# Nine warm-up products, a sixth x buffer, rewritten engine lists, and the weight blocks on GpSimd's queue

## The diff under test

- The warm-up (products of ones ahead of the bias product) has 9 products in the place of 7.
- The x chunks have 6 raw buffers in the place of 5 (with 6 for their low parts); `condw_rep` moves to the place of `y_b` to make room. A load of chunk n waits for the convolution of chunk n - 6.
- The four 1 MB weight blocks and the four residual loads of `res00` leave SyncE's queue. GpSimd issues them: B11 once x chunk 4 has landed, B21 once the second side weights have, `res00` once B11 has, B12 and B22 once B21 has.
- TensorE's list changes between `product2(1)` and `side(6)`: `convolve(9)` stands ahead of `side(3)`, and chunks 11 to 13 each stand one block of work earlier.
- The lists of ScalarE and VectorE are rewritten: the same operations but for their order (the list of `take_g` is split in two calls). Their first parts are shown.

```diff
--- before.py
+++ after.py
@@ -50,7 +50,7 @@
 HALF = HID // 2
 COND_COLS = IMAGES + CHANNELS + GROUPS
 
-X_RAW = 5
+X_RAW = 6
 X_HI = 3
 Y_TILES = 4
 CONV_BANKS = 4
@@ -58,7 +58,7 @@
 UNSEEDED = 1
 SIDE_PIECES = 2
 SIDE_STEPS = KSTEPS // SIDE_PIECES
-WARM_UP = 7
+WARM_UP = 9
 GATE_TILES = 4
 GATE_BATCHES = TILES // GATE_TILES
 
@@ -110,7 +110,8 @@
         b_hi = sb("b_hi", [P, 2, HSTEPS, BANK], F32R)
         b_lo = sb("b_lo", [P, 2, HSTEPS, BANK], F32R)
         side_sb = sb("side_sb", [P, TILES, SIDE])
-        with nc.sbuf_tensor("y_b", [P, BANK], F32) as y_b:
+        with nc.sbuf_tensor("y_b", [P, BANK], F32) as y_b, \
+                nc.sbuf_tensor("condw_rep", [COND, GROUPS, PH, GC], F32) as condw_rep:
             pass
         res00 = sb("res00", [P, QUADS, BANK])
         t2 = sb("t2", [P, HSTEPS, BANK])
@@ -135,7 +136,6 @@
                 nc.sbuf_tensor("toep_raw", [P, GROUPS, 2 * P], F32) as toep_raw, \
                 nc.sbuf_tensor("toep_hi", [P, GROUPS, 2 * P], F32R) as toep_hi, \
                 nc.sbuf_tensor("x_hi", [P, X_HI, XCOLS], F32R) as x_hi, \
-                nc.sbuf_tensor("condw_rep", [COND, GROUPS, PH, GC], F32) as condw_rep, \
                 nc.sbuf_tensor("cond_sb", [COND, COND_COLS], F32) as cond_sb:
             pass
         with nc.sbuf_tensor("x_lo", [P, X_RAW, XCOLS], F32R) as x_lo, \
@@ -146,7 +146,7 @@
                 nc.sbuf_tensor("g_lo", [P, 2, TILES * P], F32R) as g_lo, \
                 nc.sbuf_tensor("gh", [P, GATE_TILES, HID], F32) as gh:
             pass
-        sb("conv_room", [P, max((X_RAW + X_HI) * XCOLS + 5 * GROUPS * P + COND_COLS + 64,
+        sb("conv_room", [P, max((X_RAW + X_HI) * XCOLS + 4 * GROUPS * P + COND_COLS + 64,
                                 QUADS * BANK + 4 * TILES * P + GATE_TILES * HID)])
 
         with nc.sbuf_tensor("ws_raw", [P, KSTEPS, SIDE], F32) as ws_raw, \
@@ -317,9 +317,6 @@
                 sp.dma_start(ws_raw[:, steps, :].rearrange("p s n -> p (s n)"), w_side[piece]
                              ).then_inc(ws_in[piece], 16)
 
-            def load_w(b):
-                sp.dma_start(flat(w_raw[:, b, :, :]), w_main[b]).then_inc(w_in[b], 16)
-
             def load_res(c, res, quad):
                 sp.dma_start(res[:, quad, :], rows_of(x_rows, int(c[0]), int(c[1]), quad)
                              ).then_inc(res_in[c][quad], 16)
@@ -340,18 +337,11 @@
             load_x(5)
             load_side(0)
             load_side(1)
-            load_w(B11)
             load_toep(3)
             load_x(6)
             load_x(7)
-            load_w(B21)
             load_x(8)
             load_x(9)
-            sp.wait_ge(y_transposed, UNSEEDED)
-            for quad in range(QUADS):
-                load_res("00", res00, quad)
-            load_w(B12)
-            load_w(B22)
             for chunk in range(10, CHUNKS):
                 load_x(chunk)
 
@@ -388,6 +378,9 @@
 
         @block.gpsimd
         def _(pool):
+            def load_w(b):
+                pool.dma_start(flat(w_raw[:, b, :, :]), w_main[b]).then_inc(w_in[b], 16)
+
             pool.memset(ones[:, :].bitcast(F32), 1.0).then_inc(ones_ready, 1)
             pool.memset(ident[:, :], 0.0).then_inc(ident_zeroed, 1)
             pool.iota(iota[:, :], pattern=[[1, EXPERTS]], base=0, channel_multiplier=0,
@@ -395,6 +388,18 @@
             pool.wait_ge(ident_zeroed, 1)
             pool.affine_select(out=ident[:, :], in_=ident[:, :], compare_op=ALU.not_equal, fill=1.0,
                                base=0, pattern=[[-1, P]], channel_multiplier=1).then_inc(consts_ready, 1)
+
+            pool.wait_ge(x_in[4], 16)
+            load_w(B11)
+            pool.wait_ge(ws_in[1], 16)
+            load_w(B21)
+            pool.wait_ge(w_in[B11], 16)
+            pool.wait_ge(y_transposed, UNSEEDED)
+            for quad in range(QUADS):
+                pool.dma_start(res00[:, quad, :], rows_of(x_rows, 0, 0, quad)).then_inc(res_in["00"][quad], 16)
+            pool.wait_ge(w_in[B21], 16)
+            load_w(B12)
+            load_w(B22)
 
         @block.tensor
         def _(pe):
@@ -577,16 +582,16 @@
             side(1)
             convolve(8)
             product2(1)
+            convolve(9)
             side(3)
-            convolve(9)
             convolve(10)
             side(4)
+            convolve(11)
             product1(2)
-            convolve(11)
+            convolve(12)
             product2(2)
-            convolve(12)
+            convolve(13)
             side(5)
-            convolve(13)
             convolve(14)
             side(6)
             product1(3)
...
@@ -705,11 +710,10 @@
                 act.wait_ge(diff_ready, batch + 1)
                 nc.scalar.activation(ed[:, :], diff[:, :], ACT.Exp).then_inc(exp_ready, 1)
 
-            def take_g(batch):
+            def take_g(batch, k):
                 act.wait_ge(g_transposed, batch + 1)
-                for k in range(2):
-                    nc.scalar.activation(g_hi[0:HALF, k, batch * BANK:(batch + 1) * BANK], gate_bank(batch, k), ACT.Copy
-                                         ).then_inc(g_hi_ready, 1)
+                nc.scalar.activation(g_hi[0:HALF, k, batch * BANK:(batch + 1) * BANK], gate_bank(batch, k), ACT.Copy
+                                     ).then_inc(g_hi_ready, 1)
 
             def split_lw(cols, k):
                 act.wait_ge(lw_in, 16)
@@ -720,106 +724,109 @@
             act.wait_ge(ones_ready, 1)
             nc.scalar.activation(scratch[:, :], ones[:, 0:1].bitcast(F32), ACT.Exp)
 
-            for chunk in range(UNSEEDED, CONV_BANKS):
-                seed_bias(chunk)
+            for n in range(1, 4):
+                seed_bias(n)
+            split_toep(2)
+            seed_bias(4)
+            split_x(4)
             split_y(0)
-            seed_bias(4)
+            split_x(5)
+            seed_bias(5)
             split_y(1)
-            seed_bias(5)
-            split_toep(2)
-            split_x(4)
+            split_ws(0)
             split_y(2)
-            split_x(5)
-            split_ws(0)
+            split_ws(1)
+            seed_bias(6)
             split_y(3)
-            split_ws(1)
-            split_y(4)
-            seed_bias(6)
-            split_y(5)
-            split_toep(3)
-            split_x(6)
             for step in range(HSTEPS):
                 split_b(M_B11, step)
+            split_x(6)
+            split_toep(3)
+            split_x(7)
+            seed_bias(7)
+            split_y(4)
+            split_y(5)
+            for step in range(3):
+                split_b(M_B21, step)
+            copy_p1(0)
+            split_b(M_B21, 3)
             copy_side(0)
-            seed_bias(7)
-            split_x(7)
+            split_x(8)
+            seed_bias(8)
+            split_y(6)
+            split_toep(0)
+            split_x(9)
+            seed_bias(9)
+            copy_p1(1)
+            split_toep(1)
             copy_side(2)
-            seed_bias(8)
-            copy_p1(0)
-            split_toep(0)
-            split_toep(1)
-            for step in range(HSTEPS):
-                split_b(M_B21, step)
-            split_y(6)
-            copy_p1(1)
-            split_x(8)
-            seed_bias(9)
+            seed_bias(10)
             split_y(7)
-            seed_bias(10)
-            split_x(9)
-            copy_side(1)
             seed_bias(11)
             split_x(10)
+            copy_side(1)
+            split_x(11)
...
@@ -1059,160 +1065,170 @@
             add_bias(0)
             transpose_y(0)
             transpose_y(1)
-            split_y(0)
-            split_y(1)
-            transpose_y(2)
             split_toep(2)
             split_x(4)
+            split_y(0)
+            transpose_y(2)
+            split_x(5)
+            split_y(1)
+            split_ws(0)
             split_y(2)
-            transpose_y(3)
-            split_x(5)
-            split_ws(0)
+            split_ws(1)
+            for n in range(3, 6):
+                transpose_y(n)
             split_y(3)
-            split_ws(1)
-            transpose_y(4)
-            transpose_y(5)
-            split_y(4)
-            split_y(5)
+            for step in range(HSTEPS):
+                split_b(M_B11, step)
             split_toep(3)
             split_x(6)
-            for step in range(HSTEPS):
-                split_b(M_B11, step)
             split_x(7)
+            split_y(4)
+            for step in range(3):
+                split_b(M_B21, step)
+            split_y(5)
             transpose_y(6)
+            split_b(M_B21, 3)
+            split_x(8)
+            split_y(6)
             split_toep(0)
+            split_x(9)
+            sum_s1(0)
+            transpose_y(7)
             split_toep(1)
-            for step in range(HSTEPS):
-                split_b(M_B21, step)
-            split_y(6)
-            transpose_y(7)
-            split_x(8)
+            sum_t1(0)
             split_y(7)
-            sum_s1(0)
```

(194 more changed lines are left out.)

## The program it belongs to

```python
# conditioned grouped convolution: x (128, 64, 1024), weight (64, 16, 9), 4 groups
out = lax.conv_general_dilated(x, weight, (1,), [(4, 4)], feature_group_count=4)
out = out + (c @ c_weight.T)[:, :, None] + bias[None, :, None]
# feed-forward with a gated low-rank side path, on the 64 rows of each image
base = xf @ base_W.T                                   # (8192, 1024) x (1024, 1024)
top_vals, top_idx = top_k(xf @ gate_W.T, 2)            # 28 experts
h = einsum('nd,erd->ner', xf, lora_A) * (gate_full * 2.0)[:, :, None]     # rank 8
result = x + base + einsum('ner,eor->no', h, lora_B)
```

## Where the time went without the edit

| | kernel before |
|---|---|
| median of 3 runs | 166.81 us |
| profiled execution, its own time | 166.03 us |
| its span, slowest core (the cores: 160.8 to 164.4) | 164.4 us |
| TensorE (PE) busy | 155.7 us, 95% |
| VectorE (DVE) busy | 114.4 us, 70% |
| ScalarE (ACT) busy | 65.6 us, 40% |
| mean DMA rate | 119 GB/s (19.50 MB) |

### Profiler output for the unedited kernel

One profiled execution on the slowest core, in us unless ns is written; L12 is line 12 of the kernel. 1 busy time (PEld: TensorE's weight loads), 2 busy tenths in 40 slices (PEclk: granted clock), 3 DMA queues, 4 the chain that ended last, 5 costly groups with the idle time before them and its releaser, 6 DMA issues.

```text
span 164.4 us, 2668 instructions; the slowest of 8 cores (160.8 to 164.4 us)
## 1 busy us (share of the span) xinstructions
PE 155.7 (95%) x761; PEld 127.0 (77%) x761; DVE 114.4 (70%) x220; ACT 65.6 (40%) x125; POOL 1.0 (1%) x8
## 2 busy tenths in 40 slices
PE   6899997999998999699999999999999999999993
PEld 5544695889897889498978888888888888888893
DVE  0128889599598568989899999999649973331121
ACT  3128749972624244544871453992000630000000
POOL 2000000000000000000000000000000000000000
PEclk9999999999999999999999999999999999999999
DMA  5748999998204000000998000003740621111111
GB/s 108 176 143 200 303 272 314 328 352 303 77 0 129 0 0 4 2 0 0 187 307 246 0 2 0 4 0 129 254 130 0 234 91 64 64 64 64 64 68 64
DMA packets 8782, 19.50 MB, mean 119 GB/s; under 512 B 1104, under 2 KB 1872, under 8 KB 8144
## 3 DMA queue, kind: packets, MB, share of 16 engines
q1 hardware_dynamic: 8624, 19.29, 38.1%
q10 hardware_dynamic: 144, 0.04, 0.2%
HBM read 15.13 MB, written 4.19 MB: 118 GB/s over the span
## 4 chain that ended last, share of the span: by engine, by line
PE 69%; DVE 11%; DMA 9%; issue 4%; ACT 3%; SPq 1%; DVEq 0%; ACTq 0%
PE ps_y L467 22%; PE ps_x L467 18%; PE ps_y L475 7%; DMA x_raw<-x_conv 7%; PE ps_x L475 6%; PE ps_y L455 5%; PE ps_x L435 4%; DVE y_raw L855 3%; ACT a_hi L646 2%; DMA cond_sb<-cond_both 2%; PE ps_x L421 2%; DVE w_raw L890 1%; PE ps_y L404 1%; PE ps_y L544 1%; PE ps_x L532 1%
## 5 line engine op out<-in xcount | busy, mean ns | idle before, releaser
L467 PE MATMUL ps_y<-b_hi,a_hi 128*128 128x512 f32 x64 | 25.0, 391 | 0.6 <-ACT b_hi L684 0.6
L467 PE MATMUL ps_y<-b_lo,a_hi 128*128 128x512 f32 x64 | 25.1, 392 | 0.4 <-DVE b_lo L877 0.4
L467 PE MATMUL ps_y<-b_hi,a_lo 128*128 128x512 f32 x64 | 24.9, 390 | 0.0
L684 ACT ACTIVATE b_hi<-w_raw 128x512 fp32r<-128x512 f32 x24 | 13.1, 621 | 16.8 <-PE ps_y L467 16.8
L939 DVE TENSOR_TENSOR res<-ps_x,res 128x512 f32<-128x512 f32 x15 | 10.2, 688 | 13.4 <-PE ps_x L475 9.7
L467 PE MATMUL ps_x<-b_lo,a_hi 128*128 128x512 f32 x44 | 17.2, 392 | 0.3 <-DVE b_lo L877 0.3
L467 PE MATMUL ps_x<-b_hi,a_hi 128*128 128x512 f32 x44 | 17.3, 393 | 0.0
L467 PE MATMUL ps_x<-b_hi,a_lo 128*128 128x512 f32 x44 | 17.2, 390 | 0.0
L939 DVE TENSOR_TENSOR res<-ps_y,res 128x512 f32<-128x512 f32 x16 | 10.8, 686 | 8.2 <-PE ps_y L475 8.2
L646 ACT ACTIVATE a_hi<-y_raw 128x512 fp32r<-128x512 f32 x16 | 10.0, 628 | 15.2 <-DVE y_raw L855 15.2
L855 DVE STREAM_TRANSPOSE y_raw<-ps_x 128x512 f32<-128x512 f32 x15 | 10.6, 711 | 6.5 <-PE ps_x L435 6.2
(11 more groups left out here) (98 smaller groups left out, 262.9 us busy)
## 6 DMA issues: line engine op xcount, KB each, us to landing
x_raw<-x_conv SPq DMA_DIRECT2D x16, 258.0 KB, 6.7
w_raw<-w_main SPq DMA_DIRECT2D x4, 1024.0 KB, 15.9
res<-x_rows SPq DMA_DIRECT2D x16, 256.0 KB, 6.5
out_rows<-res SPq DMA_DIRECT2D x15, 256.0 KB, 2.1
ws_raw<-w_side SPq DMA_DIRECT2D x2, 504.0 KB, 7.0
lw_raw<-w_lora SPq DMA_DIRECT2D x1, 896.0 KB, 8.3
toep_raw<-toep SPq DMA_DIRECT2D x4, 128.0 KB, 6.0
out_rows<-res SPq DMA_DIRECT2D x2, 128.0 KB, 1.7
```

Source lines behind the costliest of these rows:

```text
L467: last = nc.tensor.matmul(bank, a[:, slot, step, :], b[:, matrix % 2, step, :], start=(start and step == 0 and i == 0), stop=(stop and ste ...
L684: nc.scalar.activation(b_hi[:, m % 2, step, :], b_raw(m, step), ACT.Copy).then_inc(b_hi_ready, 1)
```

## Measured

Change in run time: -2.6%.

| | before | after |
|---|---|---|
| median | 167.06 us (10 runs) | 161.98 us (10 runs) |
| ratio | | 0.9738, 95% interval 0.9693 to 0.9782 |
| start of product 6, by core | 78.86 to 82.46 us | 77.04 to 81.48 us |
| start of side(0) to start of product 6, by core | 62.3 to 63.4 us | 58.4 to 63.2 us |
| TensorE's waits of over 0.15 us from 8 us on, the one inside product 6 included, by core, summed | 3.3 to 3.8 us | 0 on four cores, 0.3 to 2.8 us on the others |

A forecast was written before the change was run, and what follows sets the result against it. TensorE was taken to bound the kernel. Savings of 0.8 us (warm-up), 1.2 us (loads) and 1.6 us (side products), less 0.4 us of new waits, gave 3.2 us: 166.8 - 3.2 = 163.6 us, 80% range 161.3 to 166.9 us.

The forecast's parts named there:

- The bound: TensorE after 83.19 us: almost no gap to the end, so only its idle and slow stretches before 83 us can change.
- Two side products wait 0.59 and 1.60 us for rounded results: Before product 6: two side products wait for the tile's rounding; the new list puts other work before them, saving 1.6 us.
- Loads come late between 13 and 27 us: Around product 1: late loads cause waits; the sixth buffer issues chunk 5 and later about 6 us earlier, saving 1.2 us.
- Two more warm-up products bring the faster pace forward: Start of the convolution: two more products fill the gap before the bias product, saving 0.8 us, at most 1.7 us.
- New waits of the rewritten lists: In the rewritten lists before product 6: new waits cost 0.4 us, counted against the gains.
- GpSimd's queue may deliver blocks late: Late B11, B21: products 1, 2 wait some 3 us more, about 168.8 us; slower by over 1% has chance 0.12.

## Review

### Why the prediction was right in sum, and wrong in two of its terms

It forecast 163.6 us (161.3 to 166.9) for a kernel that takes 161.98 us where the one before takes 167.06: ratio 0.9738 (0.9693 to 0.9782).

**The main cause of the 4.4 us is the new order of the lists of all three compute engines, taken together.** With those lists alone on the kernel before, it took 162.32 us, ratio 0.9781 (0.9743 to 0.9818), 3.6 us of the gain. TensorE had waited 3.3 to 3.8 us a core between the first chunks and product 6; with the lists alone it waited 0 to 1.4 us. The stretch from side(0) to product 6 took 62.3 to 63.4 us by core before, and 58.9 to 59.8 us with the lists alone.

- *The bound: TensorE works almost without a gap from product 6 on, so that only the stretch ahead of it can move.* Right. On the slowest core before, product 6 begins at 82.46 us and the kernel ends 82.0 us later; on core 4 of the changed kernel it begins at 77.53 us with 81.4 us to go. Of the 0.6 us between, 0.33 us are a wait inside product 6.
- *Two side products wait 0.59 and 1.60 us for rounded results, worth 1.6 us.* Right in place, too small. With the lists alone these waits and one of 0.33 us are gone, and so are those in product 1, which the prediction had given to late loads. The step did not see how the gain comes about. TensorE's new order alone made the kernel slower, 170.75 us (ratio 1.0271), and the other two lists alone did too, 169.34 us (1.0191). In the first case ScalarE stood 4.95 us at the copy of a side product that TensorE had moved back; behind it stood the rounding of a chunk, behind that, in VectorE's list, the transpose for the next side product, and TensorE waited 2.00 us; in the second TensorE stood 2.7 us for a copy that ScalarE's new list holds back until after chunk 11. The Trainium skill, PSUM — Partial Sum Buffer, section "Engine vs sequencer instructions", says that the queues of ScalarE and VectorE are strictly first in, first out; both stretches agree, as nothing ready passed the copy that waited.
- *Loads come late between 13 and 27 us; the sixth buffer and the second queue are worth 1.2 us.* This step failed. The loads alone left the time as it was, 165.86 us, ratio 0.9993 (0.9967 to 1.0019), though they came early: the x chunk that had landed at 24.9 us, in the chain just ahead of product 1, landed at 17.4 us. The lists held the work back. ScalarE had paused only 0.29 us for that chunk; with the loads brought forward it still rounded the chunk at 24.91 us and the block at 25.43 us, and TensorE still waited 0.25 and 0.52 us in product 1 (0.65 and 0.42 us before). With ScalarE's and VectorE's new lists alone, and the loads as before, no core waited in product 1. Nor did all chunks go out 6 us earlier, as the step has it: chunk 5 did (4.8 us for 11.0 us), chunk 6 waited for the first convolution and went out at 11.0 us for 13.5 us.
- *Two more warm-up products bring the faster pace forward, 0.8 us.* This step failed too. The changed kernel with seven took 161.11 us, ratio 0.9726 (0.9698 to 0.9754), with nine 0.9738 (0.9693 to 0.9782). The two more products did fill the gap ahead of the bias product, on seven cores of eight, but six of those seven still began the convolution at 0.34 us a weight load; of all eight cores seven did, against four before. So the gap was not what held the pace down; what sets it stays open.
- *New waits of the rewritten lists cost 0.4 us, and GpSimd's queue may deliver blocks late.* With the new lists alone no new wait of TensorE shows but those around the first side product, where six cores wait 0.2 to 1.4 us. The late blocks were named as the strongest way to a slower kernel, at 168.8 us, though 3 us on top of 166.8 us would be 169.8 us. They came, at a much smaller price in the median. With the weights back on SyncE's queue and all else as changed, the kernel took 160.19 us, ratio 0.9656 (0.9627 to 0.9685), 0.8% below the changed one. On core 4 SyncE issues the first block at 6.52 us and the third at 19.05 us; GpSimd, behind its waits, issues them at 12.05 and 26.56 us (with seven warm-up products). VectorE waits for the third on one core with one queue and on all eight of the changed kernel. From product 1 to product 6 the one queue takes 52.8 to 52.9 us on every core, the changed kernel 52.8 to 54.2 us on cores 4 to 7. On three of the other cores the named way shows itself: the third block landed at 36.8 to 39.2 us, TensorE then waited 0.30 to 2.79 us for a side product's rounding, and on the worst the granted clock fell to 0.83 for 10 us and the whole gain ahead of product 6 was gone. That is one execution; how often it happens isn't shown. The Trainium skill, Trainium Kernel Development and Optimization, section "Key Constraints", says that transfers of SyncE's, ScalarE's and GpSimd's queues run on the same 16 DMA engines, so that issuing from several saves only issue time; the two measured times agree in that the second queue brought no gain.

That the sum came out right is thus partly luck: 2.0 us were counted for warm-up and loads that do not give them alone, against 3.6 us from the lists where 1.6 us were counted. The sixth buffer seems to pay once the lists can use it. With the old lists and GpSimd's queue it brought nothing (165.86 us). New lists with five buffers, one queue and seven warm-up products took 162.32 us, with six buffers and nine products 160.19 us. As two products more showed nothing by themselves, the 2.1 us are put to the buffer; the buffer was not tried by itself. On the slowest core with five buffers, side(0) waited 0.89 us and its next part 0.49 us behind side weights that came late, and with six neither wait is there on the slowest core.

### What to carry to other kernels

Where engines work through fixed lists that wait on one another, price a new order of one list against the others' lists: find, for each product that moves, which copy or rounding in another list waits for it, and what stands behind that. A DMA in the chain just ahead of a wait doesn't make the load its cause; look how long the engine between them paused for it (0.29 us here), and what in its list would have held it back without the load. And if a load goes to a second queue, compare the time at which it is issued there, with its waits, to the time in the first queue once that has been freed.

### What the hardware showed that was not expected

- The slow pace at the start is there before the convolution, and comes and goes from core to core. Over the 64 cores of the eight profiled executions (the two kernels and six others), 37 ran the bias product ahead of it, eight products of 16 columns, at 0.33 us a weight load. They went on at 0.33 to 0.34 us for the first 4 to 8 loads of the convolution, and took 7.9 to 9.7 us from the first chunk to chunk 4. On the other 27 the bias product's loads had reached 0.19 us by its fifth, and 26 of them ran the whole convolution at full pace, 6.5 to 6.8 us. When the bias product began doesn't tell the two apart (5.0 to 5.9 us on the 37, 4.9 to 6.2 us on the 27), and neither does the warm-up: of 16 cores with nine products 11 are among the 37, of 48 with seven 26. That the 37 begin the convolution later (6.7 to 7.6 us) follows from their bias product, which takes 1.6 to 1.7 us for 0.9 to 1.1 us. The Trainium skill, TensorE: Matmul & The Clock Gate, section "What's actually happening", says that the number of products at the low level differs from run to run of one kernel; these counts agree.
- The column of the granted clock can hide that pace. It reads 1.00 on all of these 37 cores. On the one core whose convolution began at full pace and then had four loads of 0.32 to 0.33 us, it reads 0.57 from 8 to 12 us. There the slow loads are the lower level of the clock, 1.2 GHz; on the 37 the same duration suggests it, which no column shows.
- A wait of TensorE in mid-kernel can cost more than its length. On one core, behind waits of 2.0 and 2.3 us, the granted clock was 0.83 in the 10 us around each, and one group of eight side products took 1.91 us where it took 1.10 us before; on that core idle time grew by 2.1 us and the stretch by 5.2 us. It doesn't always fall: in the same kernel it fell behind the wait of 2.0 us on four cores of eight and behind the one of 2.3 us on all eight, and in another kernel behind a wait of 2.7 us on seven of eight. Waits of 0.59 and 1.60 us in the kernel before left the granted clock at 1.00.
